# Key and value units with 128 stationary columns per matmul in place of strips of 32, and a reordered last block of sums

### What does this kernel compute?

```python
def _L0_xattn_ref(x, context, context_mask, Wq, Wk, Wv, Wo):
    ...
    q = (x @ Wq).reshape(B, N, HEADS, hd).transpose(0, 2, 1, 3)
    k = (context @ Wk).reshape(B, M, HEADS, hd).transpose(0, 2, 1, 3)
    v = (context @ Wv).reshape(B, M, HEADS, hd).transpose(0, 2, 1, 3)
    scores = jnp.einsum('bhid,bhjd->bhij', q, k) * scale
    ...
    attn = jax.nn.softmax(scores, axis=-1)
    out = jnp.einsum('bhij,bhjd->bhid', attn, v)
    out = out.transpose(0, 2, 1, 3).reshape(B, N, DIM)
    return out @ Wo
...
x = x + _L0_xattn_ref(_layernorm(x, axis=-1), ctx_768, ...)
x = x + _L0_attn_ref(_layernorm(x, axis=-1), ...)
x = x + _L0_ffn_ref(_layernorm(x, axis=-1), ...)
```

### Which lines change?

A unit's nine products are no longer each cut into four matmuls of 32 stationary columns that write 32 partitions each, but are one matmul of 128 stationary columns. In the last block the sums of steps 485, 487, 493 and 495 go to the DMA; those of steps 502 and 503 are taken from TensorE and go to VectorE; the two DMA sums are loaded and folded in later; and the load of the second output weight waits for the first `polar` of the self attention.

```diff
-ON_PE = [i for i in range(STEPS - 12, STEPS) if i % 4 > 1]
-ON_DMA = [i for i in range(STEPS - 32) if i % 8 == 5]
-FOLDED = {488: 1, 498: 3}
+ON_PE = [i for i in range(STEPS - 8, STEPS) if i % 4 > 1]
+ON_DMA = sorted([i for i in range(STEPS - 16) if i % 8 == 5] + [487, 495])
+LANDED = {492: (1, 487), 501: (3, 495)}
+FOLDED = {497: 1, 503: 3}
...
-                if i in (482, 490):
-                    g = 1 if i == 482 else 3
-                    name, value = beside_sum(469 if g == 1 else 477)
+                if i in LANDED:
+                    g, last = LANDED[i]
+                    name, value = beside_sum(last)
                     e.wait_ge(S[name], value)
                     e.wait_ge(S["prj"], 4)
                     if g == 3:
-                        e.wait_ge(S["add"], added(488))
+                        e.wait_ge(S["add"], added(497) - 1)
                     e.dma_start(att.rearrange("p a n -> p (a n)"), dsum[1, g // 2]).then_inc(S["land"], 16)
...
             choose(e, "sp")
+            e.wait_ge(S["polar"], 1)
             e.dma_start(wo2[:], A["wo2"].rearrange("(k p) n -> p k n", p=128)).then_inc(S["wo2"], 16)
...
-                for n, r in ((n, r) for n in range(lo, hi) for r in range(0, 128, 32)):
+                f = u % 4 * 128
+                for n in range(lo, hi):
                     c, wi, ci_ = PRODUCTS[n]
-                    f = u % 4 * 128 + r
                     if u < 4:
-                        p = e.matmul(ps[r:r + 32, at, :], wk[:, wi, c, f:f + 32], chl[:, j, ci_, c, :],
+                        p = e.matmul(ps[:, at, :], wk[:, wi, c, f:f + 128], chl[:, j, ci_, c, :],
                                      start=n == 0, stop=n == 8)
                     else:
-                        p = e.matmul(ps[r:r + 32, at, :], chl[:, j, ci_, c, f:f + 32], wv[:, wi, c, :],
+                        p = e.matmul(ps[:, at, :], chl[:, j, ci_, c, f:f + 128], wv[:, wi, c, :],
                                      start=n == 0, stop=n == 8)
...
-                landed, alone = b == 0 and g % 2, b == 0 or g == 0
+                landed, alone = b == 0 and g % 2, b == 0 or g < 2
                 if b and alone:
                     e.wait_ge(S["klo"], 128)
+                    e.wait_ge(S["okr"], 4 + g)
```

### Where does the old version spend its time?

How to read it: one execution, slowest core, us unless ns; L and a number is a source line. 1 busy time by engine, 2 the same in 40 slices (tenths; PEclk the granted TensorE clock), 3 DMA queues, 4 the chain that set the end, 5 groups by cost and what they waited for, 6 DMA issues and landing times.

```text
span 1900.7 us, 52502 instructions
## 1 busy us (share of the span) xinstructions
PE 1832.3 (96%) x22796; PEld 668.4 (35%) x22796; DVE 1583.9 (83%) x1470; ACT 1476.7 (78%) x1670; POOL 94.4 (5%) x117
## 2 busy tenths in 40 slices
PE   8999999999999999999999999999998989999895
PEld 4333333333333333333333333333332445556431
DVE  7688888888888889978888988888898488787655
ACT  3799998999999999879999999999987365655221
POOL 2000000000000000000000000000000000001103
PEclk9999999999999999999999999999999999999998
DMA  3134333343222333313323233222321000005785
GB/s 134 57 85 94 92 74 74 76 89 67 62 63 63 76 71 85 123 25 78 85 63 62 63 74 74 63 63 63 74 84 68 25 1 2 2 1 204 251 309 166
DMA packets 52954, 156.06 MB, mean 82 GB/s; under 512 B 4593, under 2 KB 20977, under 8 KB 44529
## 3 DMA queue, kind: packets, MB, share of 16 engines
q0 software_dynamic: 11200, 71.31, 19.2%
q1 hardware_dynamic: 41088, 80.54, 11.9%
q10 hardware_dynamic: 432, 0.79, 0.1%
HBM read 75.03 MB, written 77.59 MB: 80 GB/s over the span
## 4 chain that ended last, share of the span: by engine, by line
PE 50%; issue 36%; DVE 7%; DMA 3%; ACT 3%; POOL 2%; POOLq 0%; SPq 0%; DVEq 0%; ACTq 0%
PE ps L1220 12%; PE ps L1239 10%; PE ps L1100 7%; PE ps L1097 7%; PE ps L1326 3%; PE ps L1262 2%; PE ps L1367 2%; PE ps L1321 1%; DMA dsum<-pt 1%; PE ps L1287 1%; POOL dsum L1052 1%; PE ps L1205 1%; PE ps L1335 1%; ACT pt L1752 1%; PE ps L1382 1%
## 5 line engine op out<-in xcount | busy, mean ns | idle before, releaser
L1752 ACT ACTIVATE pt<-ps,bias 128x1024 f32<-128x1024 f32 x1024 | 1085.9, 1114 | 138.5 <-PE ps L1239 100.3
L1908 DVE TENSOR_TENSOR dacc<-dacc,pt 128x2048 f32<-128x2048 f32 x438 | 1001.1, 2286 | 98.2 <-ACT pt L1752 91.1
L1220 PE MATMUL ps<-pt,vt 128*32 128x512 f32 x4096 | 491.7, 598 | 1.2 <-DVE oacc L1921 0.8
L1239 PE MATMUL ps<-qst,kst 32*128 32x512 f16 x6144 | 422.8, 377 | 5.1 <-ACT pt L1752 4.9
L1100 PE MATMUL ps<-wsm 128*32 128x512 f16 x4608 | 272.3, 380 | 0.0
L1097 PE MATMUL ps<-wsm 128*32 128x512 f16 x4464 | 263.6, 380 | 0.7 <-DVE kst L1835 0.7
L1239 PEld LDWEIGHTS ps<-qst,kst 32*128 32x128 f16 x6144 | 112.7, 92 | 388.2 <-ACT pt L1752 211.0
L1220 PEld LDWEIGHTS ps<-pt,vt 128*32 128x32 f32 x4096 | 107.4, 109 | 264.9 <-issue 257.2
L1100 PEld LDWEIGHTS ps<-wsm 128*32 128x32 f16 x4608 | 110.5, 96 | 152.1 <-issue 53.8
L1097 PEld LDWEIGHTS ps<-wsm 128*32 128x32 f16 x4464 | 107.0, 96 | 148.5 <-issue 51.7
L1835 DVE SCALAR_TENSOR_TENSOR kst<-ps,kst 128x512 f16<-128x512 f32 x128 | 88.0, 689 | 48.1 <-ACT kst L1555 44.4
(11 more groups left out here) (238 smaller groups left out, 1211.2 us busy)
## 6 DMA issues: line engine op xcount, KB each, us to landing
dsum<-pt POOLq DMA_DIRECT2D x60, 1024.0 KB, 8.3
wsm<-in_ctx SPq DMA_DIRECT2D x31, 768.0 KB, 8.9
wx<-in_gate SPq DMA_DIRECT2D x10, 512.0 KB, 8.7
wx<-in_fc SPq DMA_DIRECT2D x10, 512.0 KB, 9.8
wx<-in_proj SPq DMA_DIRECT2D x10, 512.0 KB, 9.1
xbuf<-xn SPq DMA_DIRECT2D x16, 256.0 KB, 9.7
xn<-dsum SPq DMA_DIRECT2D x4, 1024.0 KB, 4.9
obuf<-oe SPq DMA_DIRECT2D x16, 256.0 KB, 4.2
```

Of the source, the lines that this page charges most:

```text
L1220: p = e.matmul(ps[32 * h:32 * h + 32, 6, :], vt[:, kb % 2, ch, c:c + 32], pt[:, (2 * i + h // 2) % RING, h % 2, :], start=ch == 0, stop=ch ...
L1239: p = e.matmul(ps[:, score_at(i, r), :], kst[32 * r:32 * r + 32, kb % 2, g, ki, ch * 128:ch * 128 + 128], qst[32 * r:32 * r + 32, b, g, qi ...
L1752: e.activation(pt[:, (2 * i + half) % RING], ps[:, at:at + 2, :], ACT.Exp, bias=bias[:, 4 * kb + ch:4 * kb + ch + 1], scale=SCORE).then_in ...
L1908: e.tensor_tensor(own_heads, own_heads, probs, ALU.add).then_inc(S["add"], 1)
```

### What were the times without the change?

| | |
|---|---|
| median of 3 runs | 1902.35 us (1902.02 to 1904.92) |
| the profiled execution's own time | 1903.46 us |
| its span in the profile | 1900.7 us |
| TensorE matmul busy | 1832.3 us (96%), 22796 matmuls |
| VectorE busy | 1583.9 us (83%) |
| ScalarE busy | 1476.7 us (78%) |
| granted TensorE clock, mean | 0.991 of full speed |

### What happened to the run time?

New time over old: 1.0017, so close to no change.

| | before | after |
|---|---|---|
| median of 12 runs | 1902.51 us (1900.62 to 1904.92) | 1904.95 us (1902.84 to 1907.16) |
| ratio | | 1.0017, 95% interval 1.0009 to 1.0024 |
| the profiled execution's own time | 1903.46 us | 1902.96 us |
| its span | 1900.7 us | 1901.2 us |
| TensorE matmul busy | 1832.3 us, 22796 matmuls | 1832.0 us, 15976 matmuls |

The changed kernel is slower, by 0.17%. The two profiled executions differ by 0.5 us the other way: a trace is one run and not the median. Almost a third of the matmuls are gone and the busy time is the same.

The account below looks back on a forecast made before the run. The prediction took TensorE to bound the block loop. With 2.5 us off for the units, 2.5 us off at the end and nothing for the later load, it forecast 1897 us, between 1874 and 1911 us.

Parts of the forecast that it names:

- A unit (nine products for keys or values) takes 2.05 us at full width: Block loop on TensorE: 1.94 us of streaming plus 0.10 to 0.15 us changeover, against 2.06 us in strips.
- the prediction's own comparison: Block loop: the full-width f32 projection takes 3.63 us, an equal amount of f32 streaming in strips 3.57, about 0.06 more.
- the 0.10 to 0.15 us: Block loop, each full-width unit: the estimated time for changing over from and to scores in strips of rows.
- the projection's extra: Block loop, strongest opposing case: full width pays 0.20 us beyond streaming, unit 2.13 us, 18 us added, about 1918 us.
- The saving: Block loop: full-width units take 0.01 us less each, 251 times, so 2.5 us come off.
- The later load of the second output weight changes nothing: Load of the second output weight: moving it later was claimed to change nothing.
- The last block gains 2.5 us: End of the block loop: ones-matmuls of steps 502 and 503 and a 1.17 us check wait go, 2.5 us off.

### Why was the prediction wrong?

The prediction said 1897 us, faster by some 5 us; the kernel took 1904.95 us against 1902.51, slower by 0.17%. The main cause is the reordered sums of the last block, where TensorE now stands idle for 4.09 us until VectorE has worked off its additions: with the sums undone, and the full-width units and the later load kept, the kernel took 1898.14 us, 0.35% less than the whole change by the ratios to the kernel before.

- *A unit (nine products for keys or values) takes 2.05 us at full width, since the array loses about as much in changing over.* The number held, in part by luck. Starts lie 2.05 us apart, and nine matmuls at 0.215 us leave about 0.11 us that does not stream, as four strips did. By the Trainium skill's page "TensorEngine Tiling (Array Packing)", section Key Properties, a change of tiling mode drains the engine; the trace agrees as far as a phase lasts longer than its streaming in both forms. But the prediction's own comparison, a full-width projection that takes 0.06 us longer than the same streaming in strips, gave 0.12 + 0.06 us for the changeover and a unit of 2.12 us; the 0.10 to 0.15 us that it then took was a choice, and why the f16 units are spared the projection's extra no run shows. The saving was forecast as 2.5 us; 0.007 us a unit make 1.8 us, and with the units alone the kernel took 1898.89 us against 1901.88 (0.06 to 0.24% less).
- *The later load of the second output weight changes nothing.* This held within the measurement: with it alone the kernel took 0.9995 of the time before (0.9986 to 1.0004).
- *The last block gains 2.5 us, as ones-matmuls and a wait of 1.17 us go.* This is the step that failed. Between the exponentials of step 488 and of step 511, the last of the cross attention, 4.0 us were lost (70.48 against 66.47 us). The prediction looked at what TensorE no longer does, and priced VectorE's two additions without asking what waits for them. TensorE's sum of the second group waits for step 503's addition, and ahead of that stand, one after the other, the first group's check, the fold of the fourth group's landed sum, and the addition itself. Before, VectorE was idle for 2.99 us there; after, TensorE is idle for 4.09 us. Nor was the gain ahead of it kept. With VectorE's two additions and without the further sums on the DMA, step 505's exponentials come 49.21 us after step 488's, against 49.52 us with neither, although the ones-matmuls and the wait for the check are gone: step 502's addition stands ahead of the check, which starts 46.30 us after step 488's exponentials in place of 43.92 in the kernel before, and ScalarE waits 2.15 us for it ahead of those exponentials.
- *Where the 4.0 us come from.* They all lie behind step 505's exponentials: from there to step 511's the kernel before takes 16.95 us, the changed one 1470.39 - 1449.43 = 20.96. The fold (VectorE's addition of a sum that the DMA made) is 2.28 us between check and addition. With the DMA part undone it is not there, and the steps then take 1467.85 - 1449.09 = 18.76 us. The other 1.8 us come with VectorE's two additions, and TensorE's clock has a large share in them. The three phases behind the 4.09 us of idleness take 1458.04 - 1452.85 = 5.19 us from start to start, where at full clock such ones-matmuls take 1.00 (1444.40 to 1445.40 in the kernel before), scores 0.75 and sixteen matmuls of the values 1.86 us, 3.6 in all: 1.6 us. With VectorE's two additions and without the DMA part the same phases take 5.18 us, and the stretch from step 488 on is 1.5 us longer than with neither. An estimate from these numbers: but for the low clock, VectorE's additions would have cost little there. No run has the wait without the low clock. The granted clock was 0.92 and then 0.69 of full speed in the two stretches below, 0.50, the lower of its two levels, from 1454.50 to 1456.00 us, and 1.00 in the same two stretches before.

The granted clock after, by stretches (us; busy us of each engine; PEclk is the granted clock):

```profile
1448.00:1454.00 6.00, 1.91 (x20) 0.31 (x20) 5.99 (x5) 3.54 (x4) 0.00 (x0) 0.92 0.48 182
1454.00:1458.00 4.00, 4.00 (x32) 0.73 (x28) 3.83 (x4) 1.95 (x2) 0.00 (x0) 0.69 0.00 0
```

TensorE was idle for most of the first stretch (1.91 us busy of 6.00) and runs part of the second at half clock: scores that start 0.75 us before the next phase elsewhere start 1455.95 - 1454.55 = 1.40 us before it here. The Trainium skill's page "TensorE: Matmul & The Clock Gate", section "What's actually happening", names the two levels, 1.2 and 2.4 GHz; the trace agrees in the factor of nearly two.

- *ScalarE's 5.1 us of waiting for the ring*, the buffers of exponentials that the DMA still reads, were not forecast either. In the traces they cost little: with TensorE's sums of steps 502 and 503 put back and the DMA's kept, a wait of 3.52 us stays and the stretch is 0.95 us longer than with neither. TensorE's waits between steps 488 and 505 are 0.43, 2.71 and 0.30 us there, and 0.70, 0.66 and 1.18 us with neither: most of the ring's wait takes the place of others. By the median of eleven runs that kernel is 2.0 us (0.09% by the ratios) slower than the one with neither, which the noise covers.

What stays open: undoing the sums gave 6.7 us, of which 4.0 lie in the last steps of the traces. Most of the rest of the difference between the trace of the whole change and that of the change without the sums lies in the experts' part, where the latter behaves as the kernel before (its scatter lands after 2.73 us too). The chain that ended last, after and then before:

```profile
1789.31 3.98 DMA xbuf<-xn,diu
1793.30 4.61 DMA xe<-xbuf
...
1797.96 1.11 PE ps L1253 x4
1799.07 2.96 PE ps L1290 x8
```

```profile
1791.89 2.73 DMA xbuf<-xn,diu
1794.64 4.62 DMA xe<-xbuf
...
1799.30 0.66 PE ps L1250 x4
1799.95 1.87 PE ps L1287 x8
```

A scatter lands 1.25 us later, TensorE idles 2.69 us in place of 1.40, and the matmuls behind it take 4.07 us for 2.53, at a granted clock of 0.68 from 1798 to 1803 us where it was 1.00 before: together 2.8 us. The same is seen in the trace with VectorE's additions alone (4.08 us to land, 4.4 us lost), and in none of the other six traces. One trace a kernel does not tell whether it is chance. Nor is the sum of the parts exact: the units alone make 0.9985, the later load alone 0.9995 and the sums alone 1.0017, which would be 0.9997 together; measured was 1.0017, and the intervals are wide enough for much of that, not for all. With the sums alone the last steps take 4.9 us longer, and the kernel only 0.17%, 3.2 us. Of the difference 0.8 us lie outside the span from the first to the last instruction: a run takes 1.8 us more than its span there, and 2.6 us more in the kernel before (medians).

### What carries over to other kernels?

When work moves from one engine to another, follow the receiving engine's order up to the instruction that others wait for: an engine with slack on average can have none ahead of a closing sum. Two moves that each cost little in the traces (0.95 and 1.5 us) can queue up in front of the same wait (4.0 us), so undo them one at a time. And fewer, larger matmuls gain only what the path loses between starts: almost a third fewer gave 0.007 us a unit.

### What did the runs show of the hardware?

- Four strips of 32 columns side by side last hardly longer than one full-width f16 matmul: 2.06 us for 36 against 2.05 us for 9, both between scores in strips of rows.
- A wait of 4.1 us cost TensorE more than the wait: the scores behind it took 1.40 us from start to start in place of 0.75, at a granted clock of 0.50, in both traces shown with such a wait. A wait of 2.71 us, in the kernel with the DMA part alone, left the scores behind it at 0.76 us.
- An accumulating DMA of 1 MB that must follow another of the same sum held its ring buffer until ScalarE had waited 3.5 us, and that kernel's last steps were still no more than 0.95 us longer.
